# Two gathers in flight in layer 0 of a graph network kernel, counted on two semaphores

**Profiler page.** One profiled execution on the slowest core, in us unless ns is written; L12 is line 12 of the kernel. 1 busy time (PEld: TensorE's weight loads), 2 busy tenths in 40 slices (PEclk: granted clock), 3 DMA queues, 4 the chain that ended last, 5 costly groups with the idle time before them and its releaser, 6 DMA issues.

```text
span 10880.8 us, 141611 instructions
## 1 busy us (share of the span) xinstructions
PE 4705.7 (43%) x39273; PEld 3468.5 (32%) x39273; DVE 5500.1 (51%) x20233; ACT 2275.7 (21%) x5671; POOL 8199.6 (75%) x8294
## 2 busy tenths in 40 slices
PE   5578878787444444444444444222222222222222
PEld 4456656555222222222222222221222212222122
DVE  9866666655667676666766767222121221212212
ACT  6755545554111111111111111000000000000000
POOL 6787777777577777777777777677777777777777
PEclk6788888888666666666666666555555555555555
DMA  3233333333544444444444444211111111111112
GB/s 81 56 103 122 130 117 124 124 128 115 160 148 141 144 141 141 147 142 144 141 141 148 141 144 142 54 28 28 28 28 28 28 28 28 28 28 28 28 28 39
DMA packets 485430, 1012.61 MB, mean 93 GB/s; under 512 B 191444, under 2 KB 237540, under 8 KB 484548
## 3 DMA queue, kind: packets, MB, share of 16 engines
q1 hardware_dynamic: 227204, 742.28, 18.5%
q0 software_dynamic: 257920, 266.40, 13.5%
HBM read 558.25 MB, written 453.13 MB: 93 GB/s over the span
## 4 chain that ended last, share of the span: by engine, by line
POOL 64%; issue 23%; PE 7%; DVE 3%; DMA 1%; ACT 1%; POOLq 0%; DVEq 0%; SPq 0%; ACTq 0%
POOL rows L798 37%; POOL w_parts L798 27%; PE y_ps L1137 3%; PE block_ps L1224 2%; DVE ystage L1459 2%; PE sums_ps L1189 1%; PE y_ps L1216 0%; ACT scr L936 0%; DMA y_table<-ystage 0%; DMA rows<-h_table,idx_st 0%; PE signs_ps L1216 0%; POOLq L442 0%; PE y_ps L1142 0%; DVEq L1453 0%; POOLq L441 0%
## 5 line engine op out<-in xcount | busy, mean ns | idle before, releaser
L798 POOL DMA_INDIRECT rows<-y_table,idx_st x3234 | 3053.8, 944 | 1077.0 <-issue 1077.0
L798 POOL DMA_INDIRECT w_parts<-y_table,idx_st x3212 | 3032.4, 944 | 978.9 <-issue 978.9
L1565 DVE TENSOR_SCALAR rr<-rr 128x64 f32<-128x64 f32 x198 | 42.4, 214 | 4257.3 <-PE block_ps L1166 4257.3
L798 POOL DMA_INDIRECT rows<-h_table,idx_st x1452 | 1751.6, 1206 | 486.9 <-issue 453.8
L1327 PE MATMUL sums_ps<-onehot,rows 128*64 128x64 f32 x6468 | 761.2, 316 | 2716.8 <-DMA rows<-y_table,idx_st 2716.8
L1327 PE MATMUL sums_ps<-w_parts 128*64 128x64 f32 x6424 | 753.3, 315 | 2664.2 <-DMA w_parts<-y_table,idx_st 2655.8
L1327 PEld LDWEIGHTS sums_ps<-onehot,rows 128*64 128x64 f32 x6468 | 712.0, 225 | 2793.7 <-issue 1353.2
L1327 PEld LDWEIGHTS sums_ps<-w_parts 128*64 128x64 f32 x6424 | 707.2, 225 | 2737.7 <-issue 2263.0
L902 ACT ACTIVATE idx_st<-edges 128x11 int32 (+1 forms) x720 | 141.6, 211 | 6871.3 <-PE sums_ps L1327 4433.1
L926 ACT ACTIVATE ystage<-y_ps 128x512 f32<-128x512 f32 (+1 forms) x1782 | 1011.0, 568 | 1119.1 <-PE y_ps L1137 972.4
L1504 DVE TENSOR_SCALAR_CACHE_REDUCE w_raw<-edges,step_key 128x384 bf16<-128x384 f32 x1568 | 850.4, 604 | 15.6 <-DVE step_key L1484 15.6
(11 more groups left out here) (226 smaller groups left out, 6847.3 us busy)
## 6 DMA issues: line engine op xcount, KB each, us to landing
y_table<-ystage SPq DMA_DIRECT2D x396, 768.0 KB, 3.6
edges<-key_row SPq DMA_DIRECT2D x198, 832.0 KB, 6.1
y_table<-ystage SPq DMA_DIRECT2D x198, 608.0 KB, 3.3
w_raw<-key_row SPq DMA_DIRECT2D x99, 832.0 KB, 7.1
rows<-y_table,idx_st POOLq DMA_INDIRECT x3234, 2.4
w_parts<-y_table,idx_st POOLq DMA_INDIRECT x3212, 2.4
rows<-h_table,idx_st POOLq DMA_INDIRECT x1452
rr<-y_table SPq DMA_DIRECT2D x198, 64.0 KB, 1.8
```

The source lines that it names most:

```text
L798: pool.indirect_dma_start(out=rows_of(l, u)[:, j, k, 0:D], out_offset=None, in_=table, in_offset=bass.IndirectOffsetOnAxis(ap=idx_of(l, u, ...
```

**Timings so far.**

| | before |
|---|---|
| time, median of 3 (lowest to highest) | 10,888.76 us (10,880.28 to 10,891.55) |
| profiled execution, its own time | 10,882.57 us |
| its span, mean granted clock | 10,880.8 us, 0.635 |
| layer 0's gathers, first to last start | 509.7 to 2727.4 us |
| layer 0's gathers | x1452, 1751.6 us busy, 1206 ns mean |
| POOL busy over the span | 8199.6 us, 75% |
| PE / DVE / ACT busy over the span | 4705.7 / 5500.1 / 2275.7 us |
| software DMA queue (the gathers) | 257,920 packets, 266.40 MB |
| hardware DMA queue (the rest) | 227,204 packets, 742.28 MB |

**Reference program.**

```python
# edge_index = (src, dst), 412500 edges, dst sorted; D = 64
h = jnp.maximum(_layernorm(x, axis=-1), 0.0)
# layer 0
src_norm = jnp.clip(out_deg, 1.0) ** (-0.5)
dst_norm = jnp.clip(in_deg, 1.0) ** (-0.5)
msgs = (h * src_norm[:, None])[src]
x = x + segment_sum(msgs, dst) * dst_norm[:, None]
h = jnp.maximum(_layernorm(x, axis=-1), 0.0)
# two relational layers, W: [2, 65, 64, 64]
def _rgcn_conv(x, src, dst, edge_type, W_r, W_root, b):
    seg = dst * r + edge_type
    msg = x[src]
    agg = segment_sum(msg, seg, num_segments=n * r).reshape(n, r, d)
    cnt = segment_sum(ones, seg, num_segments=n * r).reshape(n, r, 1)
    mean = agg / jnp.maximum(cnt, 1.0)
    return jnp.einsum('nrd,rdk->nk', mean, W_r) + x @ W_root + b
for l in range(2):
    h = relu(_rgcn_conv(h, ...)) + relu(h @ res_W[l] + res_b[l])
x = x + h
```

**Change tried.** In layer 0 a gather is now counted on one of two semaphores, in turn, and POOL waits ahead of a gather until the one two ahead of it has landed. PE waits on both semaphores for all gathers up to the end of its group. The first round of the loop over pairs of steps is written out, so that its first two gathers have no wait. Layers 1 and 2 are left as they are.

```diff
--- before.py
+++ after.py
@@ -96,13 +96,14 @@
     NEAR = 4
     NE = NBK + NBK % 2
     BY_DVE = ((1, 1),)
+    FLIGHT = 2
     DVE_EVICTS = len(BY_DVE) * CHUNKS
     ACT_EVICTS = 2 * FILLS - DVE_EVICTS
     GB = 4
     GROUPS = -(-NH // GB)
     FAR_SRC = 1 << 14
     assert T == J * K and S % 2 == 0 and NBK * P * RX < 1 << 24
-    assert FC * NBK <= BANK and N + OFF < FAR_SRC and Q % 2 == 0 and ALONE in range(4)
+    assert FC * NBK <= BANK and N + OFF < FAR_SRC and 2 * T % FLIGHT == 0 and Q % 2 == 0 and ALONE in range(4)
     HP_WORDS = NBK * 3 * D // 2
     XTRA = max(2 * GB * P, HP_WORDS + Q * T - 3 * ETP)
     HP0 = 3 * ETP + XTRA - HP_WORDS
@@ -376,7 +377,8 @@
         w_ready = [sem(f"w_ready{l}") for l in range(2)]
         passed = sem("passed")
         out_saved = sem("out_saved")
-        gathered = [[[sem(f"gathered{l}{u}{j}") for j in range(J)] for u in range(2)] for l in range(3)]
+        gathered = [None] + [[[sem(f"gathered{l}{u}{j}") for j in range(J)] for u in range(2)] for l in (1, 2)]
+        flown = [sem(f"flown{g}") for g in range(FLIGHT)]
         idx_staged = [sem(f"idx_staged{l}") for l in range(3)]
         onehot_ready = [sem(f"onehot_ready{l}") for l in range(3)]
         agg_done = [sem(f"agg_done{l}") for l in range(3)]
@@ -431,6 +433,10 @@
 
         FIRST = turns_from(0, 0, 0, (1,), BODY[0] if BODIES else 1)[0]
         LEAVING = turns_from(0, 1 + BODIES * BG, 1 + BODIES * BH, (1,) + (0,) * ALONE + (1,) * (LAST - 1), 0)
+
+        def flight_at(i, g):
+
+            return g % FLIGHT, i * (2 * T // FLIGHT) + g // FLIGHT
 
         def spread_root_at(n):
 
@@ -790,6 +796,19 @@
                         n = YG * NBK
                         for slot in range(2):
                             pool.wait_ge(y_saved[l - 1][slot], 16 * ((n + 1 - slot) // 2 + 1))
+                    def gather_alone(i, u, j):
+                        q = (i * 2 + u) * J + j
+                        wait_alone(pool, idx_staged[0], q + 1)
+                        wait_alone(pool, agg_done[0], q + 1)
+                        for k in range(K):
+                            way, n = flight_at(i, (u * J + j) * K + k)
+                            if not isinstance(n, int) or n:
+                                wait_alone(pool, flown[way], n * 16)
+                            pool.indirect_dma_start(
+                                out=rows_of(0, u)[:, j, k, 0:D], out_offset=None, in_=table,
+                                in_offset=bass.IndirectOffsetOnAxis(ap=idx_of(0, u, j)[:, k:k + 1], axis=0))\
+                                .then_inc(flown[way], 16)
+
                     def gather_group(s, u, j, tiles):
                         q = s * J + j
                         wait_alone(pool, idx_staged[l], q + 1)
@@ -800,12 +819,20 @@
                                 in_offset=bass.IndirectOffsetOnAxis(ap=idx_of(l, u, j)[:, k:k + 1], axis=0))\
                                 .then_inc(gathered[l][u][j], 16)
 
-                    with pool.Fori(0, S // 2 - 1 if l else Q // 2) as i:
+                    if l == 0:
+                        for u in range(2):
+                            for j in range(J):
+                                gather_alone(0, u, j)
+                        with pool.Fori(0, Q // 2 - 1) as i:
+                            for u in range(2):
+                                for j in range(J):
+                                    gather_alone(i + 1, u, j)
+                        continue
+
+                    with pool.Fori(0, S // 2 - 1) as i:
                         for u in range(2):
                             for j in range(J):
                                 gather_group(i * 2 + u, u, j, K)
-                    if l == 0:
-                        continue
 
                     for u in range(2):
                         for j in range(J):
@@ -1183,7 +1210,9 @@
                             pe.wait_ge(sums_read[0], s + 1)
                             clear_sums(u, D + 1)
                         pe.wait_ge(onehot_ready[0], s * J + j + 1)
-                        pe.wait_ge(gathered[0][u][j], half * (16 * K) + 16 * K)
+                        for g in range(FLIGHT):
+                            way, n = flight_at(half, (u * J + j + 1) * K + g)
+                            pe.wait_ge(flown[way], n * 16)
                     for k in range(k0, k1):
                         c = column_of(j * K + k, T, LEFT)
                         ins = nc.tensor.matmul(sums_ps[u][0:D + 1, c:c + W], rows_of(0, u)[:, j, k, 0:D + 1],
```

**After the run.** Slower: a run takes 6.8% more time than it did.

The changed kernel takes 11,621.65 us (median; 11,618.6 to 11,647.51), the kernel before 10,887.55 in the same comparison. The ratio is 1.0679, 95% interval 1.0668 to 1.0691: slower by 734 us, where 200 were forecast, and beyond the range.

What follows compares the result with a forecast made beforehand. The prediction took POOL's gathers to set layer 0's pace, with almost no slack. It summed 10,889 + 150 (landing and restart) + 50 (late landings) to about 11,090 us, range 10,940 to 11,330.

Steps and rivals of the forecast that it cites:

- POOL is what layer 0 waits for: Layer 0, 550 to 2700 us: 1403 gathers busy 1701.8 us, idle 452.5, so time added per gather has almost no slack.
- The landing takes about 2.48 us from the gather's start: Layer 0's gathers: a landing takes 2.48 us from the gather's start, against 2.50 us since the one two ahead started.
- The restart behind the landing: POOL in layer 0: next gather 0.14 us after landing if quick as PE, pair 2.62 us; with 0.30 us behind, 2.78.
- The term: Layer 0, landing plus restart shared by two gathers: 0.06 to 0.14 us for some 1450 gathers, 87 to 203 us.
- Late landings add 50 us: Layer 0: POOL cannot issue past a late gather with two in flight; another 50 us, estimated without a row for layer 0.
- The rival: Layer 0: landing at 2.4 us precedes 2.50, wait hides in 0.30 us; stays 10,889 us; within 0.2% 0.11, faster 0.05.

**Why the prediction was right in its direction and wrong in its size.**

The main cause of the slowdown: with two gathers in flight, POOL starts a gather some 3.25 us after the one two ahead of it in place of 2.50 us, because a gather needs about 2.45 us to land and 0.77 us more pass until POOL starts the next. POOL sets the pace of layer 0, so that is about 490 of the 758 us by which layer 0's gathers grew. Late landings are most of the rest.

The split is worked out from the trace of the changed kernel. 91 of its gathers last over 2 us, 4.7 us on average in place of 0.94, nearly all of them while DVE writes one-hots (a DVE burst). For 1270 gathers no such burst lies between them and the one two behind. Those two start 3.27 us apart at the median and 3.64 us on average, and 2.50 us at the median in the kernel before. Half of each difference falls on one gather: (3.27 - 2.50) / 2 x 1270 = 489 us for the undisturbed round trip, (3.64 - 3.27) / 2 x 1270 = 235 us for the late ones (with some 30 us of pauses, told at the end), together 724 us.

**POOL is what layer 0 waits for: right.** The prediction said that the 1403 gathers from 550 to 2700 us fill that stretch without slack. The whole loss of 734 us lies in layer 0, whose gathers spread over 2975.5 us in place of 2217.7, and with the stores of y cut small the kernel before kept its pace (2216.2 us). What PE then waits for is in the profile after; the line behind it is the kernel before, from 550 to 2700 us:

```profile
L1218 PE MATMUL sums_ps<-onehot,rows 128*65 128x64 f32 x2904 | 349.6, 295 | 879.4 <-DMA rows<-h_table,idx_st 879.4
```
```profile
L1189 PE MATMUL sums_ps<-onehot,rows 128*65 128x64 f32 x2794 | 264.6, 251 | 202.7 <-DMA rows<-h_table,idx_st 202.7
```

PE waits 879.4 us for gathers ahead of these matmuls, against 202.7 in nearly the whole of layer 0 before. The lower granted clock there (mean 0.74 over the gathers' stretch, 0.84 before) slows matmuls of an engine that is itself waiting: POOL waited 950.9 us for landings and 3.8 us for PE. So it isn't the cause of the loss.

**The landing takes about 2.48 us from the gather's start: right.** With one in flight the time from the gather's start to the passed wait has a median of 2.48 us. The Trainium skill ("DMA: Bandwidth & Descriptors", section on the anatomy of one DMA) puts a fixed 2.0 us plus bytes / 436e3 us on such a DMA; for 128 rows of 256 B that is an estimate of 2.08 us, and the trace, whose span begins with POOL's instruction, has 2.4 to 2.5.

**The restart behind the landing takes 0.14 us, as on PE, or at most the 0.30 us between two gathers: wrong, and this step failed.** It takes 0.77 us: 0.02 to the wait, then 0.75. The same number could be read before the prediction. Apart from its first gather, the trace before has ten places at which POOL's wait for PE, ahead of a group, passed late; at each the gather starts 0.747 to 0.749 us behind the passed wait. One of them, from the sequencer's and the engine's records (start, duration, event):

```
1681.079  0.017  wait ahead of a gather passes
1681.828  0.942  gather starts
```

Elsewhere in that kernel this time isn't seen, since POOL's sequencer runs ahead of the gathers: it passes a group's wait 15.1 us (median) before the group's first gather starts. The 0.30 us between two gathers is no measure of it. With six in flight the sequencer passes a gather's wait 5.0 us (median) before that gather starts, and 0.30 us lie between two gathers all the same. A wait that passes over 1.25 - 0.75 = 0.50 us behind the start of the gather ahead pushes the next gather past its 1.25 us. With two in flight 1139 of the 1450 waits pass so late. The 1079 of them whose gather ahead is not in a DVE burst are late by 783 us in all, beside the 758 us by which the gathers grew. The register instruction behind the wait isn't what takes the time: the first 66 gathers have none, and theirs is 0.75 us too.

The Trainium skill ("DMA: Bandwidth & Descriptors", section on the anatomy of one DMA) says that a wait happens on the issuing sequencer before dispatch; the trace agrees, as the 0.75 us stand between the passed wait and the gather. The Trainium skill puts dispatch at about 50 ns in the same section; the 0.75 us from the passed wait to the gather's start, measured with no limit, with one and with two in flight alike, decide what a restart costs here.

The term was 0.06 to 0.14 us a gather in the sum, 150 us in all; it is (3.25 - 2.50) / 2 = 0.37 us, and about 490 us in all.

**Late landings add 50 us: wrong by a factor of five.** With the stores of y cut to 64 columns a group, two in flight lengthened layer 0's gathers by 606 us over the kernel before with the same small stores; with the whole stores by 758. So 152 us go with the stores. With small stores the undisturbed round trip is 3.24 us, which makes 472 us by the same working, so some 130 remain for late landings even then. With the whole stores it is 758 - 489, some 270 us. Of the gathers that no DVE burst held, a tenth take over 2.76 us from their start to the passed wait with one in flight, over 3.02 with two in flight and small stores, over 3.70 with two and the whole stores. A limit of two turns such a delay into idle time of POOL. In the kernel before POOL went on issuing: cutting the stores changed its stretch by 1.5 us.

**The rival, no change because the landing comes within 2.50 us and the wait hides in the 0.30 us between gathers: wrong at this depth, right at a greater one.** With two in flight 950.9 us of POOL's idle time end with a landing. With six in flight, 3.25 / 6 = 0.54 us a gather is far below 1.25, and the kernel took 10,904 us (ratio 1.0017, 1.0007 to 1.0026). So neither the waits nor the alternating semaphores cost the time, the depth does.

The depths together, with 1.25 us as POOL's own step:

| in flight | 3.25 / depth | time, us | stretch of the gathers, us |
|---|---|---|---|
| 1 | 3.25 | 13,821.7 | 5165.7 |
| 2 | 1.62 | 11,621.7 | 2975.5 |
| 3 | 1.08 | 11,065.3 | 2402.9 |
| 6 | 0.54 | 10,904.1 | 2231.3 |
| a whole group (before) | | 10,887.6 | 2217.7 |

That three in flight still cost 185 us in the stretch, where 90 were expected, is late landings again: 241 waits pass over 0.50 us behind the start of a gather ahead that is not in a DVE burst, by 203 us in all.

What stays open is the some 130 us that are there with small stores too. The pauses told at the end are about 30 us of them, by an estimate; no run took the rest apart.

**What to carry to other kernels.**

A limit on transfers in flight costs nothing only where (landing + restart of the issuer) / depth stays below the issuer's own step, with room for the slowest landings: here 3.25 us stood against 1.25, so that two were too few, three had room for the median landing but lost 1.7% to late ones, and six cost 0.17%. The restart must be taken from a place in the trace at which the same engine, with the same kind of instruction, came out of a real wait; the gap between two unheld instructions or the restart of another engine does not show it. An engine that may not issue past a late transfer, and has no slack of its own, turns each late one into time.

**What the hardware showed that was not expected.**

POOL's 0.75 us from a passed wait to the start of an indirect gather hardly varies: with one in flight it is 0.748 to 0.749 us from the 1st to the 90th percentile of its 1451 waits. The longest is 3.50 us.

With a limit of two POOL also paused for longer at counts of gathers that are 112 apart (with one in flight 113). This is one such place, with two in flight and small stores (start, duration, idle time before):

```profile
1920.56 0.94 POOL L814 DMA_INDIRECT rows<-h_table,idx_st  x1 [1.02 <-DMA rows<-h_table,idx_st]
1921.83 0.95 POOL L814 DMA_INDIRECT rows<-h_table,idx_st  x1 [0.33 <-issue]
1926.46 0.94 POOL L814 DMA_INDIRECT rows<-h_table,idx_st  x1 [3.69 <-issue]
```

The idle time is 3.69 us where its neighbours have about 1.0, some 2.7 us more. The wait ahead of this gather had passed at 1922.99 us, so 3.47 us went by in place of 0.75. Twelve such pauses would be some 30 us, an estimate. In the kernel before the gaps at these counts are 0.30 us. No run looked for the cause.
